# A selective-scan kernel: four and two pair additions on POOL in the fourth and seventh channel tile, in place of three and three

### What is the reference?

```python
    dt = jax.nn.softplus(dt_raw * w_dt + b_dt)
    A_bar = jnp.exp(dt[..., None] * A)
    Bx = dt[..., None] * Bp[:, :, None, :] * xc[..., None]
    def step(h, inp):
        a, bx, c = inp
        h = a * h + bx
        y = jnp.sum(h * c[:, None, :], axis=-1)
        return (h, y)
    ...
    y = y + xc * D_param
    y = y * jax.nn.silu(z)
    return y @ W_out + residual

x = x + 0.5 * ffn(_layernorm(x))
x = x + mamba(_layernorm(x))
x = x + 0.5 * ffn(_layernorm(x))
```

### Which lines change?

The table `ADDED_IN` gives the number of pairs that POOL adds in each channel tile: four in tile 3 (the fourth), three in tiles 4 and 5, two in tile 6 (the seventh); before it was three in each. There are twelve in a block as before. `TURNS` gives PE's order: at each of the 8 slots of a tile, the pairs that it sums there. With three added pairs it is the order of before. With four, pair 3 is summed one slot later, together with pair 4; with two, pair 2 keeps its slot and pair 1 moves into it.

```diff
 SUMS = [(-1,), (), (0, 1), (2,), (3,), (4,), (5,), (6,)]
-ADDED_SUMS = [(-1,), (), (0,), (1,), (2, 3), (4,), (5,), (6,)]
-ADDED = [m for m in range(3 * PAIRS, 7 * PAIRS) if m % PAIRS in (0, 1, 2)]
+TURNS = {0: SUMS, 2: [(-1,), (), (0,), (1, 2), (3,), (4,), (5,), (6,)],
+         3: [(-1,), (), (0,), (1,), (2, 3), (4,), (5,), (6,)],
+         4: [(-1,), (), (0,), (1,), (2,), (3, 4), (5,), (6,)]}
+ADDED_IN = {3: 4, 4: 3, 5: 3, 6: 2}
+ADDED = [k * PAIRS + p for k in ADDED_IN for p in range(ADDED_IN[k])]
 GATE = 1
 SHARED = 4
...
             def slot(b, par, m, scan, pre_on, ahead_on, post_on):
                 k, q = divmod(m, PAIRS)
                 def sums():
-                    for pair in (k * PAIRS + i for i in (ADDED_SUMS if k * PAIRS in ADDED else SUMS)[q]):
+                    for pair in (k * PAIRS + i for i in TURNS[ADDED_IN.get(k, 0)][q]):
                         if (scan if pair >= 0 else post_on):
                             add_pair(b, pair)
```

### What does the profiler show before the change?

How to read it: one execution, slowest core, us unless ns; L and a number is a source line. 1 busy time by engine, 2 the same in 40 slices (tenths; PEclk the granted TensorE clock), 3 DMA queues, 4 the chain that set the end, 5 groups by cost and what they waited for, 6 DMA issues and landing times. The chain is left out here.

```text
span 4306.1 us, 37432 instructions
## 1 busy us (share of the span) xinstructions
PE 3860.0 (90%) x9104; PEld 1630.8 (38%) x9104; DVE 4042.1 (94%) x3181; ACT 3121.8 (72%) x6935; POOL 3511.5 (82%) x2595
## 2 busy tenths in 40 slices
PE   5788998989999898998989989898998989999787
PEld 2233433434344343433434334343433434344333
DVE  2599999999999999999999999999999999999997
ACT  4677777777777777777777777777777777777564
POOL 2488888888888888888888888888988888888796
PEclk8899999999999999999999999999999999999999
DMA  2303013131211313013131211213112131211200
GB/s 76 116 28 111 32 37 105 43 111 32 84 59 47 101 40 110 34 37 103 44 111 32 85 56 49 101 40 109 34 37 103 44 111 32 80 61 44 91 15 15
DMA packets 126155, 279.93 MB, mean 65 GB/s; under 512 B 23392, under 2 KB 23392, under 8 KB 125936
## 3 DMA queue, kind: packets, MB, share of 16 engines
q1 hardware_dynamic: 125936, 277.54, 19.6%
HBM read 242.85 MB, written 34.64 MB: 64 GB/s over the span
## 5 line engine op out<-in xcount | busy, mean ns | idle before, releaser
L542 POOL TENSOR_TENSOR bx<-u,b_all 128x1024 f32<-128x1024 f32 x1024 | 2416.8, 2364 | 385.6 <-DVE hs L1277 355.4
L1277 DVE TENSOR_TENSOR_SCAN hs<-hs,bx 128x1024 f32<-128x1024 f32 x1024 | 2343.3, 2288 | 48.2 <-POOL bx L542 28.4
L982 PE MATMUL ys<-prod,ident 128*128 128x512 f32 x3712 | 1803.9, 616 | 267.3 <-DVE prod L1254 259.9
L750 ACT ACTIVATE hs<-dt,neg_a 128x512 f32<-128x512 f32 x2048 | 1331.8, 682 | 33.1
L1254 DVE TENSOR_TENSOR prod<-hs,c_all 128x1024 f32<-128x1024 f32 x1024 | 1245.2, 1216 | 15.9
L982 PEld LDWEIGHTS ys<-prod,ident 128*128 128x128 f32 x3712 | 689.2, 194 | 1224.3 <-issue 712.3
L746 ACT ACTIVATE states<-hs 128x2 f32<-128x2 f32 x1022 | 173.4, 170 | 944.4 <-DVE prod L1254 943.5
L945 PE MATMUL xb<-xnT,w_in 128*128 128x512 f32 x1024 | 466.6, 598 | 6.7 <-DVE xc_shared L1182 3.2
L945 PE MATMUL pre_bank<-xnT,w_in 128*128 128x512 f32 x1024 | 462.3, 594 | 3.1 <-DVE xc_shared L1182 0.6
L945 PE MATMUL post_bank<-w_out,zs 128*128 128x512 f32 x960 | 431.6, 592 | 0.0
L945 PEld LDWEIGHTS xb<-xnT,w_in 128*128 128x128 f32 x1024 | 192.6, 191 | 266.2 <-issue 244.9
(11 more groups left out here) (194 smaller groups left out, 3688.5 us busy)
## 6 DMA issues: line engine op xcount, KB each, us to landing
w_in<-in_L_attn_W_in SPq DMA_DIRECT2D x256, 256.0 KB, 2.6
b_all<-params_d SPq DMA_DIRECT2D x128, 512.0 KB, 5.8
c_all<-params_d SPq DMA_DIRECT2D x128, 512.0 KB, 5.1
pre_x<-in_L_attn_x SPq DMA_DIRECT2D x64, 256.0 KB, 2.9
skip_d<-pre_l SPq DMA_DIRECT2D x64, 256.0 KB, 2.0
post_x<-skip_d SPq DMA_DIRECT2D x62, 256.0 KB, 2.8
out_dram<-post_x SPq DMA_DIRECT2D x62, 256.0 KB, 2.0
dt_raw<-params_d SPq DMA_DIRECT2D x16, 256.0 KB, 3.3
```

The costliest lines, as they stand in the source:

```text
L542: pool.tensor_tensor(bx[:, (m + 1) % 2, :, :], u[:, k % 2, :].rearrange("p (o t) -> p o t", o=1).to_broadcast((P, 2, BT)), b_all[:, 2 * q: ...
L750: act.activation(hs[:, n % RING, h, :], dt[:, k % 2, :], ACT.Exp, scale=neg_a[:, k, 2 * q + h:2 * q + h + 1]).then_inc(decay_ready, 1)
L982: ins = pe.matmul(ys[:, :], ident[:, :], prod[:, pair % PRODS, h, :], start=False, stop=i == PAIRS - 1 and (added or h == 1))
L1277: dve.tensor_tensor_scan(hs[:, m % RING, :, :].rearrange("p h t -> p (h t)"), hs[:, m % RING, :, :].rearrange("p h t -> p (h t)"), bx[:, m ...
```

### How long did it take before?

| what | before |
|---|---|
| device time, median of 3 | 4308.59 us (4307.27 to 4308.69) |
| profiled execution | 4307.89 us, span 4306.1 us |
| DVE busy | 4042.1 us (94%) |
| PE busy | 3860.0 us (90%) |
| POOL busy | 3511.5 us (82%) |
| ACT busy | 3121.8 us (72%) |
| one addition of a pair on POOL (L582), 192 in all | 1273 ns |
| one sum instruction on PE (L982), 3712 in all, two for a product | 616 ns |
| DVE's wait for PE ahead of the gate that follows the fourth tile, in the block from 1971 us | 2.8 us |

### What was expected?

The prediction took VectorE (DVE) to bound the kernel; 14 blocks x 0.84 us = 12 us of gate wait saved, with nothing coming back from the seventh tile or POOL, gave 4308.6 - 12 = 4297 us, range 4292 to 4306 us.

### Did it help?

New time over old: 0.9973, so close to no change.

The changed kernel takes 4296.27 us (median of 10 runs, 4294.78 to 4298.85) against 4308.64 us for the kernel before in the same set of runs (4306.94 to 4309.44): 12.4 us less, a ratio of 0.9973 with a 95% interval of 0.9965 to 0.9982. The profiled execution took 4296.16 us with a span of 4294.4 us, 11.7 us less than the span before.

The account below looks back on a forecast made before the run.

Parts of the forecast that it names:

- Where the time is: Steady part: VectorE busy about 97% of each block; behind the fourth tile it waits 2.8 us for PE's late last sum.
- The size: Fourth tile: one product less, two matmul instructions at 0.42 us, is 0.84 us; 14 x 0.84 = 12 us gained.
- All of it is gained: Gate behind the fourth tile: PE nearly gapless and the wait longer than 0.84 us, so VectorE gains all 12 us.
- The product given back: Seventh tile: PE is busy 29.24 of 33 us and waits for VectorE's products, so the returned product is absorbed.
- POOL's addition: Fourth tile: 1.27 us more on POOL fits its waits, 2.0 us for an absmax and 1.3 us at the end.
- The feared loss: Fourth pair's buffer 1.5 us late in each of 14 blocks: 9 us added, 4318 us; slower by over 0.2%: chance 0.07.

### Why was the prediction right?

The main cause is one identity product (the matmul by which TensorE adds a half of a pair of states to the tile's sum) less in the unbroken queue of TensorE (PE) in the fourth channel tile. It makes the last sum of that tile 0.86 us earlier, and VectorE (DVE), which bounds the kernel, waits for that sum ahead of its gate instruction, which multiplies it by the gate, in each of the 14 blocks where input and output work overlap. With that product dropped and no addition moved, the kernel took 4295.15 us against 4307.66 us before; the whole change measured 4296.27 against 4308.64 us.

- **Where the time is.** The prediction took VectorE as the bound and the wait ahead of the gate, 2.8 us, as what PE's backlog costs it. It held: busy times of the four engines stayed within 3 us, and of VectorE's waits only this one changed by more than 1 us, from 2.77 to 1.90 us in each of 14 blocks. These 14 are 38.8 of the 48.2 us that VectorE waited for such sums over the span; all 30 of them together went to 36.2 us, 12.0 us less, and the span became 11.7 us shorter.
- **The size.** It was worked out as 14 x 0.84 = 12 us, with 0.42 us, a mean over all of PE's instructions in the fourth tile, for each of a product's two. The identity products alone start 0.43 us apart in the trace, 0.86 us for a product, which gives 14 x 0.86 = 12.0 us; the kernel gained 12.4 us.
- **All of it is gained.** That needs a queue without a gap and a wait longer than the saving. Both were read from the trace before: TensorE was busy in all 35.00 us of the tile, and the wait was 2.8 us. The test is a second product: with two of them dropped the gain was 25.4 us and the wait 1.0 us, and TensorE was still busy in all 34.67 us from one gate to the next. By that line a third product would save another 0.86 us a block and leave 0.2 us of the wait; this was not run.
- **The product given back is free.** In the seventh tile PE waits for products of VectorE (3.6 us before, 3.2 us after), so 0.68 us more of busy time lie in its gaps. With the seventh tile changed alone the kernel took 4307.65 us, the time of before.
- **POOL's addition is free.** It was to fit into a 2.0 us wait of POOL for a largest value (absmax) from VectorE in the fourth tile. That wait fell to 0.8 us, by about the 1.27 us of the addition, and a kernel with the addition took 4295.46 us where one without it, but with the same work on PE, took 4295.15 us.
- **The feared loss did not come.** It was that the fourth pair's buffer, which VectorE fills anew once its sum is made, comes free too late, with that sum a slot later, and costs 1.5 us a block. With the later sum alone the kernel took 4307.86 us against 4307.66 us, and with the later sum and the addition on POOL, but the seventh tile as before, it gained 12.2 us: no loss.

VectorE and POOL (GpSimd) could have met in one more place, at the memory. The Trainium skill, SBUF — State Buffer, section Who interferes with whom, says that a VectorE instruction with at most one SBUF input, outside the two-port modes, does not contend with GpSimd. VectorE's scans and products in this stretch read one operand from PSUM and one from SBUF, and the trace agrees: with one POOL addition more in the fourth tile, VectorE was busy 33.48 us where it had been 33.50 us, and a scan took 2288 ns in both traces.

### What carries over to other kernels?

An engine's average share hides the one stretch in which it is the limit: PE was busy 90% of the span, but in the steady blocks the bounding engine stood 2.8 us for it behind the fourth tile, 0.4 us behind the sixth and nowhere else. So cut the steady part into its stages, find the stage where a helper engine has no gap and the bounding engine waits behind it, and move single instructions from there to a stage where the same helper waits; in this kernel the gain was the real spacing of the moved instructions in the queue, times the number of blocks in which the stage comes, and it can last only until the wait is used up. Before work is put on a third engine, look for a wait of that engine just behind the new place that is as long as the work.

### What did the runs show of the hardware?

One number is worth keeping: in PE's gapless queue, at a granted clock of 1.00 (2.4 GHz), an FP32 identity product of 128x128 by 128x512 is two instructions that start 0.43 us apart (eight in a row take 3.60 us to the end of the last), so it costs 0.86 us. The duration shown for one of the two is 592 ns; twice that, 1.18 us, would have overstated the saving by more than a third.
